# A graph kernel on TensorE: the spread issued one slot earlier, and tile numbers loaded two at a time

## The chip, the cores and the metric

The kernel runs on one core of one Trainium2 chip. The metric is the device time of one execution, in microseconds (us): the median of several runs. A separate execution was taken with the hardware profiler; its rows are what is read below. The engines are TensorE (PE; its weight loads are PEld), VectorE (DVE), ScalarE (ACT), GpSimd (POOL) and SyncE (SP). A letter q behind an engine's name means its sequencer, which runs register work, waits and branches in order with the engine's instructions.

## The reference

Two layers of message passing run over a graph of 12,500 nodes with 64 features and 412,500 edges sorted by `dst`. The first layer takes unit rows of the nodes, and for each head node a softmax over its edges (the weights are normalised edge weights times beta), and adds up the tail rows with these weights. The second layer makes two hops; the logit of an edge is a bilinear form of its head's row, its tail's row and a relation vector that its type (one of 50) picks. Cut to what matters, one hop is:

```
h = concatenate([emb[head], emb[tail]]) @ fc_w.T + fc_b
e = sum(h * relation_emb[edge_type], -1)
e = where(e > 0, e, 0.2 * e)
m = segment_max(e, head);  ex = exp(e - m[head])
w = ex / segment_sum(ex, head)[head]
emb = segment_sum(emb[tail] * w, head) + emb
emb = emb / max(norm(emb), 1e-12)
```

## The kernel before

Edges are sorted on the chip into groups of 128 x 4 (a "quad" of four edges in each partition), such that all edges of one group have their heads in one tile of 128 nodes. There are 960 groups, in 120 chunks of 8. After the sort the kernel makes three passes, p = 0 (the first layer), 1 and 2 (the two hops). Each pass has a tail phase, in which TensorE fetches tail rows by one-hot matmuls and writes them to `tail_rows` in memory, and a head phase, which is what the change touches. Ahead of p = 1 and p = 2 stands a stage that makes tables.

The head phase is one software pipeline over chunks, written out by hand for each engine. Iteration m has eight slots s = 0 to 7, and works in each slot on chunks m, m - 1, m - 2 and m - 3 at once. The loop `ring_loop` holds four iterations in its body (the buffers form a ring of four), so every engine jumps back once in four chunks. Engines are ordered by semaphores alone.

In a slot the engines do the following, and each in the order of its own program:

- TensorE: in slot 2 `logit_rows` (L1807: four transposes of the logits of chunk m - 1; ScalarE copies them to `lg_rows`, L824, which raises `rows_in`). Then `spread` (L1817: one matmul that spreads the logits of one group over all partitions, into bank 2 or 3). Then, in p = 1 and 2 and in even slots, `terms` (L1794: 24 matmuls of two groups of chunk m against the table rows of their head tiles, into bank 0 or 1). Then `sums` (L1851: 12 matmuls that add up the weighted tail rows of one group of chunk m - 3, into bank 5 or 6). In slot 4 `to_edges` (L1830, in p = 0 with L1833: running maxima back to the edges of chunk m - 2).
- VectorE: `head_max` (L1392: the maximum of a spread group over the mask), in odd slots of p = 1 and 2 `select` (L1374: takes the terms of an edge's type), `rests` (L1451: the rest of a weighted row over its upper half), `add` (L1467: adds a group's sums to its tile). At a chunk's end `terms` (L1383) reduces what was selected; in slot 0 stand pieces of the next logits (L1342 first) and type one-hots; in slots 2 to 4 the scan of maxima; in slot 5 `exponents` (L1312), which waits for `to_edges`. In p = 0 it makes one-hots in place of the selection (L1440, L1303).
- GpSimd: `fetch` (L718: an indirect DMA of 128 tail rows of chunk m + 1) and `third` (L708: the third piece of the row whose rest VectorE just made).
- ScalarE: the copy of logit rows, `hide_others` (L834: the mask for `head_max`), `weigh` (L855), and two exponentials.

The waits around the change are these. `spread` of group n waits until `head_max` has read group n - 2 (`c_max`), and for n = 0 until `rows_in` of its chunk. `terms` waits for `select` of two slots' pairs before (`z_sel`), and the chunk's first one for the head one-hots (`h_oh_in`). `sums` waits for the third piece (`third_ready`), and for `add` of two groups before. `rests` and `third` of a group wait for the sums of two groups before (`g_mm`).

The position of a head tile's table rows is a value known on the chip alone. `load_tiles` brings such numbers from the array `head_tile` into registers of TensorE's sequencer by one load instruction (L1752), eight at the head of every chunk; the address steps of `terms` (L1794 on the sequencer) use them. VectorE does the same with one number a slot (L1454).

Of the kernel before, what the change touches and what calls it, by code (L numbers as in the profile page):

```python
# [15 lines left out]
RELS = 50  # L16
NT = -(-NODES // P)
# [17 lines left out]
CH = 8  # L35
# [49 lines left out]
def build(nc, x_d, src_d, dst_d, type_d, weight_d, beta_d, eps_d, rel_d, fcw_d, fcb_d, out_d):  # L85
# [17 lines left out]
    with ctx:  # L103
# [97 lines left out]
        def part(at, size, dt=F32):  # L201
            v = arena[:, at:at + size]
            return v if dt == F32 else v.bitcast(dt)
# [7 lines left out]
        head_tile = part(A_HT, QG + CH, I32)[0:1, :]  # L211
        tail_tile = part(A_TT, P * BLOCKS, I32)[0:1, :]

        php = part(A_PHP, NT * 3 * RELS // 2, BF16)
# [58 lines left out]
        at, stop = 0, A_KEEP  # L273
# [1358 lines left out]
        def _(pe):  # L1632
# [14 lines left out]
            count = banks[6][:, 0:NT]  # L1647
# [100 lines left out]
                                          flat(h)[:, b * P:(b + 1) * P], identity_bf[:])  # L1748
                    ins.then_inc(lo_mm, 1)

            def load_tiles(table, c):
                return nc.values_load_multi_w_load_instructions(  # L1752
                    table[:, bass.ds(c * CH, CH)], engines=[mybir.EngineType.PE], min_val=0, max_val=NT - 1,
                    skip_runtime_bounds_check_because="at most the last tile when made")[1]

            def tail_phase(p):
                width = D if p == 0 else XW
                table = xs0 if p == 0 else xs

                def one(i):  # L1760
                    for u in range(2):
                        c = 2 * i + u
                        tiles = load_tiles(tail_tile, c)
                        if p == 0:
                            pe.wait_ge(t_built, c + 1)
                        else:
                            pe.wait_ge(t_oh_in[u], 16 * (TAIL_ROUNDS * (p - 1) + i + 1))
                        for n in range(CH):
                            grp = CH * c + n
                            at_least(pe, t_evac, QG * p + grp - 7 if not is_int(c, 0) else 0)  # L1770
                            if p:
                                at_least(pe, t_sel, QG * (p - 1) + grp - 7 if not is_int(c, 0) else 0)
                            for r in range(R):
                                for k in range(3):
                                    ins = t.matmul(banks[n][:, r * width:(r + 1) * width],  # L1775
                                                   tail_oh[p][u][:, (n * R + r) * P:(n * R + r + 1) * P],
                                                   table[:, bass.ds(tiles[n] * (3 * width) + k * width, width)],
                                                   start=k == 0, stop=k == 2)
                            ins.then_inc(t_mm, 1)
                pe.wait_ge(t_begin, p + 1)  # L1780
                if p == 0:
                    pe.wait_ge(xs0_in, 16)
                rounds(pe, TAIL_ROUNDS, one)

            def head_phase(p):
                GB, CB, RB = QG * p, CHUNKS * p, CHUNKS // RING * p

                def terms(m, n, u, tiles):
                    zb = QG // 2 * (p - 1)
                    at_least(pe, z_sel, zb + CH // 2 * m + n - 1)  # L1790
                    for gr in (2 * n, 2 * n + 1):
                        for r in range(R):
                            for k in range(3):
                                ins = t.matmul(banks[n % 2][:, ((gr % 2) * R + r) * RELS:((gr % 2) * R + r + 1) * RELS],  # L1794
                                               head_oh[u][:, (gr * R + r) * P:(gr * R + r + 1) * P],
                                               php[:, bass.ds(tiles[gr] * (3 * RELS) + k * RELS, RELS)],
                                               start=k == 0, stop=k == 2)
                    ins.then_inc(z_mm, 1)

# [55 lines left out]

                def one(m, i, u):
                    at = Places(m, i, u)
                    tiles = None
                    if p and at.valid(0):
                        tiles = load_tiles(head_tile, m)  # L1860
                        pe.wait_ge(h_oh_in[u], 16 * (RB - CHUNKS // RING + i + 1))
                    for s in range(CH):
                        if s == 2 and at.valid(1):
                            logit_rows(*at.chunk(1))
                        lag, n = (2, s + 5) if s < 3 else (1, s - 3)
                        if at.valid(lag):
                            spread(m - lag, n, at.ring(lag))
                        if p and s % 2 == 0 and at.valid(0):
                            terms(m, s // 2, u, tiles)
                        if at.valid(3):  # L1870
                            sums(m - 3, s, at.turn(3), at.ring(3))
                        if s == 4 and at.valid(2):
                            if p == 0:
                                pe.wait_ge(h_built, m - 1)
                            to_edges(*at.chunk(2))
# [51 lines left out]
```

## Time and profile before

| what | us |
|---|---|
| runs without profiler (3) | 17254.58, 17259.41, 17263.07 |
| median | 17259.41 |
| profiled execution, whole | 17296.21 |
| its span, first to last instruction | 17294.5 |
| busy in the span: VectorE | 12557.5 |
| TensorE matmuls | 11326.0 |
| GpSimd | 9166.5 |
| ScalarE | 9081.5 |
| head phase, p = 0 (from 6755 us) | 2763 |
| head phase, p = 1 (from 10689 us) | 2711 |
| head phase, p = 2 (from 14500 us) | 2710 |

Busy times of several engines run side by side, so they do not add up to the span. The three head phases are stretches cut by hand at the first and last work of the phase.

### The profile page before, as it was taken

How to read it: one execution, taken by the hardware profiler on the slowest of the kernel's cores; microseconds unless marked ns; L12 is line 12 of the kernel's file. 1: busy time of each engine (PE TensorE's matmuls, PEld its weight loads, DVE VectorE, ACT ScalarE, POOL GpSimd, SP SyncE). 2: the span in 40 equal slices, each digit the busy share in tenths (PEclk: the TensorE clock that was granted, in tenths of full speed). 3: DMA queues.
4: the chain of work that ended last, by engine and by line, in shares of the span. 5: the costliest groups of instructions: out<-in, count | busy, mean ns of one | idle time of the engine just before them, and what ended most of it. 6: DMA issues, size and time to landing. Idle time of an engine off the chain costs nothing.

```text
span 17294.5 us, 484347 instructions
## 1 busy us (share of the span) xinstructions
PE 11326.0 (65%) x137166; PEld 9030.7 (52%) x137167; DVE 12557.5 (73%) x42970; ACT 9081.5 (53%) x30201; POOL 9166.5 (53%) x9997
## 2 busy tenths in 40 slices
PE   4976666766674552555555476777777676777775
PEld 3666666666664551333333476555555575555554
DVE  6777777777773113888888788777777787777777
ACT  0077777777773332555555234555555334555554
POOL 0077777777777776555555001555555002555554
PEclk9978887778876665555555698555555797555555
DMA  1000000000005993555555587444444586444444
GB/s 60 0 3 2 2 2 2 2 2 2 2 2 194 360 367 97 187 185 186 186 187 169 152 280 240 144 144 142 144 143 133 192 278 213 143 142 144 145 144 126
DMA packets 1087008, 2269.86 MB, mean 131 GB/s; under 512 B 281027, under 2 KB 683843, under 8 KB 961092
## 3 DMA queue, kind: packets, MB, share of 16 engines
q1 hardware_dynamic: 811716, 1842.86, 31.3%
q0 software_dynamic: 273536, 407.45, 9.5%
q8 instruction: 631, 10.34, 0.2%
q14 instruction: 1125, 9.22, 0.2%
HBM read 1445.60 MB, written 804.09 MB: 130 GB/s over the span
## 4 chain that ended last, share of the span: by engine, by line
issue 24%; POOL 20%; PE 11%; DVE 3%; ACT 1%; DMA 1%; DVEq 0%; POOLq 0%; SPq 0%; ACTq 0%
POOL arena L718 13%; PE bank L1775 8%; POOL arena L708 7%; PE bank L1851 1%; PE bank L1817 1%; PE bank L1807 1%; DVE arena L1263 1%; DVE arena L1451 1%; ACT arena L811 1%; PE bank L1891 0%; DVEq L1454 0%; DVE arena L1392 0%; PE bank L1886 0%; DMA arena<-emb_rows 0%; POOLq L707 0%
## 5 line engine op out<-in xcount | busy, mean ns | idle before, releaser
L682 POOL DMA_INDIRECT sorted_records<-arena x3232 | 3483.9, 1078 | 1861.5 <-DVE arena L1153 997.3
L718 POOL DMA_INDIRECT arena<-tail_rows,idx_c x2904 | 2867.9, 988 | 2958.7 <-DVE idx_c L1295 2307.4
L1851 PE MATMUL bank<-arena 128*128 128x65 bf16 x34560 | 2383.6, 242 | 2086.7 <-POOL arena L708 1964.1
L1851 PEld LDWEIGHTS bank<-arena 128*128 128x128 bf16 x34560 | 1973.2, 129 | 3047.4 <-issue 1650.2
L708 POOL TENSOR_TENSOR arena<-arena 128x260 bf16<-128x260 f32 x2880 | 1806.3, 627 | 2864.9 <-DVE arena L1451 2823.1
L855 ACT ACTIVATE arena<-arena,expo 128x65 f32<-128x65 f32 x11520 | 3036.8, 335 | 11.7
L1392 DVE CUSTOM_DVE_ANT_0 arena<-bank,arena 128x512 bf16<-128x512 f32 x2880 | 1983.3, 689 | 1110.2 <-PE bank L1817 759.8
L772 ACT ACTIVATE arena<-arena 128x98 bf16<-128x98 bf16 x9696 | 2774.5, 374 | 0.0
L1775 PE MATMUL bank<-arena 128*128 x34560 | 1950.7, 224 | 969.6 <-issue 711.3
L1775 PEld LDWEIGHTS bank<-arena 128*128 128x128 bf16 x34560 | 1869.7, 109 | 1050.9 <-issue 1023.5
L1817 PE MATMUL bank<-lg_rows,pick 24*128 24x512 bf16 x2880 | 1713.2, 595 | 589.8 <-issue 578.5
L811 ACT COPY arena<-bank 128x256 f32<-128x256 f32 x2880 | 1075.4, 373 | 1843.3 <-PE bank L1775 1819.6
L834 ACT ACTIVATE arena<-arena 128x512 bf16<-128x512 bf16 x2880 | 1767.5, 614 | 5.4 <-DVE group_max L1392 5.3
L1727 PE MATMUL bank<-arena 128*128 128x98 f32 x6464 | 1324.7, 338 | 444.3 <-DVE arena L1129 444.3
L824 ACT COPY lg_rows<-bank 24x512 bf16<-24x512 bf16 x360 | 206.6, 574 | 2510.8 <-PE bank L1807 2510.8
L1727 PEld LDWEIGHTS bank<-arena 128*128 128x128 f32 x6464 | 1086.0, 238 | 489.7 <-DVE arena L1129 484.1
L1794 PEld LDWEIGHTS bank<-arena 128*128 128x128 bf16 x23040 | 996.7, 118 | 453.8 <-issue 453.0
L1451 DVE TENSOR_TENSOR arena<-arena 128x260 f32<-128x260 f32 x2880 | 1225.5, 426 | 6.8 <-PE bank L1851 6.1
L694 POOL DMA_INDIRECT arena<-sorted_records,arena x960 | 998.4, 1040 | 353.2 <-issue 342.5
L1794 PE MATMUL bank<-arena 128*128 x23040 | 1123.1, 217 | 42.5 <-DMA arena<-head_one_hots 39.1
L1119 DVE SCALAR_TENSOR_TENSOR arena<-bank,arena 128x128 bf16<-128x128 f32 (+1 forms) x3232 | 1120.7, 412 | 6.4 <-PE bank L1682 6.4
L1263 DVE TENSOR_TENSOR arena<-bank,arena 128x200 f32<-128x200 f32 x1920 | 897.6, 489 | 267.9 <-ACT arena L811 133.9
(271 smaller groups left out, 18407.0 us busy)
## 6 DMA issues: line engine op xcount, KB each, us to landing
tail_rows<-arena SPq DMA_DIRECT2D x360, 1056.0 KB
arena<-tail_one_hots SPq DMA_DIRECT2D x240, 1024.0 KB, 4.9
arena<-head_one_hots SPq DMA_DIRECT2D x240, 1024.0 KB, 6.9
arena<-edge_one_hots SPq DMA_DIRECT2D x960, 256.0 KB, 3.0
arena<-tail_lo_rows SPq DMA_DIRECT2D x120, 1024.0 KB
tail_one_hots<-arena SPq DMA_DIRECT2D x120, 1024.0 KB
arena<-head_lo_rows SPq DMA_DIRECT2D x120, 1024.0 KB
head_one_hots<-arena SPq DMA_DIRECT2D x120, 1024.0 KB, 9.4
```

The lines of the kernel that those rows point to most:

```text
L682: g.indirect_dma_start(out=rec_d, out_offset=bass.IndirectOffsetOnAxis(ap=dest8[k][:, s:s + 1], axis=0), in_=rec8[k][:, 4 * s:4 * s + 4], ...
L708: g.tensor_tensor(row_third[n % 2], row_rest[n % 2], upper(row_rest[n % 2]), ALU.subtract).then_inc(third_ready, 1)
L718: g.indirect_dma_start(out=gin[u * CH + n], out_offset=None, in_=rows_d, in_offset=bass.IndirectOffsetOnAxis(ap=idx_c[u % 2][:, n:n + 1], ...
L772: ins = a.activation(oh_w[b][:, (3 * c + n) * NT:(3 * c + n + 1) * NT], oh_lo[b][:, c * P:c * P + NT], ACT.Copy, scale=w8[b][:, n * GROUP ...
L834: a.activation(mask[n % 4], head_oh[u][:, n * R * P:(n + 1) * R * P], ACT.Copy, bias=NEG, scale=-NEG).then_inc(mask_ready, 1)
L855: ins = a.activation(row, row, ACT.Copy, scale=expo[u % 2][:, n * R + r:n * R + r + 1])
L1392: v.tensor_tensor_reduce(out=junk_max, in0=banks[2 + n % 2][:, 0:R * P], in1=mask[n % 4], scale=1.0, scalar=2 * NEG, op0=ALU.add, op1=ALU.max,
L1727: ins = t.matmul(banks[4 + h][:, (s % 4) * NT:(s % 4 + 1) * NT], lo_t[b][:, s * P:(s + 1) * P], counts[q % 2], start=True, stop=True)
L1775: ins = t.matmul(banks[n][:, r * width:(r + 1) * width], tail_oh[p][u][:, (n * R + r) * P:(n * R + r + 1) * P], table[:, bass.ds(tiles[n] ...
L1794: ins = t.matmul(banks[n % 2][:, ((gr % 2) * R + r) * RELS:((gr % 2) * R + r + 1) * RELS], head_oh[u][:, (gr * R + r) * P:(gr * R + r + 1) ...
L1817: t.matmul(banks[2 + n % 2][:, 0:R * P], pick[:, n * P:(n + 1) * P], lg_rows[u % 2][:], start=True, stop=True).then_inc(c_mm, 1)
L1851: ins = t.matmul(banks[5 + n % 2][:, 0:W0], edge_oh[n // 2][:, (n % 2 * R + r) * P:(n % 2 * R + r + 1) * P], cut, start=r == 0 and k == 0, ...
```

## The change

In the head phase TensorE's order within a slot is altered. The `spread` that stood in slot s is issued in slot s - 1: in slot s TensorE makes the spread that `head_max` takes in slot s + 1. `terms` moves from behind the spread to ahead of it. The sums stay last in the slot (before `to_edges` in slot 4). The order on the other engines is the same as before.

The load of eight tile numbers at the chunk's head is replaced by a load of two ahead of each `terms`, four in a chunk. The tail phase keeps its load of eight.

```diff
-            def load_tiles(table, c):
+            def load_tiles(table, grp, count=2):
+
                 return nc.values_load_multi_w_load_instructions(
-                    table[:, bass.ds(c * CH, CH)], engines=[mybir.EngineType.PE], min_val=0, max_val=NT - 1,
+                    table[:, bass.ds(grp, count)], engines=[mybir.EngineType.PE], min_val=0, max_val=NT - 1,
                     skip_runtime_bounds_check_because="at most the last tile when made")[1]
...
-                        tiles = load_tiles(tail_tile, c)
+                        tiles = load_tiles(tail_tile, c * CH, CH)
...
-                def terms(m, n, u, tiles):
+                def terms(m, n, u):
+                    tiles = load_tiles(head_tile, m * CH + 2 * n)
                     zb = QG // 2 * (p - 1)
                     at_least(pe, z_sel, zb + CH // 2 * m + n - 1)
...
-                                               php[:, bass.ds(tiles[gr] * (3 * RELS) + k * RELS, RELS)],
+                                               php[:, bass.ds(tiles[gr % 2] * (3 * RELS) + k * RELS, RELS)],
...
                     at = Places(m, i, u)
-                    tiles = None
                     if p and at.valid(0):
-                        tiles = load_tiles(head_tile, m)
                         pe.wait_ge(h_oh_in[u], 16 * (RB - CHUNKS // RING + i + 1))
                     for s in range(CH):
                         if s == 2 and at.valid(1):
                             logit_rows(*at.chunk(1))
-                        lag, n = (2, s + 5) if s < 3 else (1, s - 3)
+                        if p and s % 2 == 0 and at.valid(0):
+                            terms(m, s // 2, u)
+
+                        lag, n = (2, s + 6) if s < 2 else (1, s - 2)
                         if at.valid(lag):
                             spread(m - lag, n, at.ring(lag))
-                        if p and s % 2 == 0 and at.valid(0):
-                            terms(m, s // 2, u, tiles)
                         if at.valid(3):
                             sums(m - 3, s, at.turn(3), at.ring(3))
```

## Rows read from the trace of the kernel before

**Rows 1.** Stages: stretch, length; busy (count) PE PEld DVE ACT POOL; clock, DMA.
```profile
6755.00:9518.00 2763.00, 1574.96 (x20640) 1005.93 (x20640) 2236.84 (x7088) 1558.75 (x5164) 1565.21 (x1922) 0.50 0.56 183
9518.00:10689.00 1171.00, 748.12 (x11910) 707.12 (x11910) 941.87 (x1438) 385.10 (x1011) 6.67 (x8) 0.85 0.71 232
10689.00:13400.00 2711.00, 1940.64 (x28228) 1378.22 (x28224) 2073.42 (x6117) 1558.44 (x5162) 1544.28 (x1921) 0.51 0.46 142
14500.00:17210.00 2710.00, 1943.68 (x28249) 1380.54 (x28246) 2077.10 (x6119) 1558.47 (x5162) 1544.78 (x1922) 0.51 0.47 142
```

**Rows 2.** Waits, p = 1: who <- for whom: us in total, times, longest.
```profile
DVE arena L1392 <- PE bank L1817: 263.9, 363, 1.1
...
PEld bank L1794 <- issue: 204.5, 474, 0.8
DVE arena L1392 <- ACT arena L834: 129.6, 130, 1.9
...
DVE at_edges L1312 <- PE bank L1830: 64.5, 119, 1.2
```

**Rows 3.** Timeline of VectorE, one chunk of p = 1: start, us, what [idle before].
```profile
12033.28 0.69 DVE L1392 CUSTOM_DVE_ANT_0 arena<-bank,arena 128x512 bf16<-128x512 f32 x1 [0.17 <-issue]
...
12035.08 0.42 DVE L1451 TENSOR_TENSOR arena<-arena 128x260 f32<-128x260 f32 x1
...
12038.56 0.69 DVE L1392 CUSTOM_DVE_ANT_0 arena<-bank,arena 128x512 bf16<-128x512 f32 x1 [0.88 <-PE bank L1817]
...
12040.86 0.69 DVE L1392 CUSTOM_DVE_ANT_0 arena<-bank,arena 128x512 bf16<-128x512 f32 x1 [0.62 <-PE bank L1817]
...
12045.80 0.26 DVE L1312 TENSOR_REDUCE at_edges<-bank 128x32 f32<-128x96 f32 x1 [0.52 <-PE bank L1830]
12046.52 0.69 DVE L1392 CUSTOM_DVE_ANT_0 arena<-bank,arena 128x512 bf16<-128x512 f32 x1 [0.47 <-PE bank L1817]
...
12050.76 0.69 DVE L1392 CUSTOM_DVE_ANT_0 arena<-bank,arena 128x512 bf16<-128x512 f32 x1 [1.02 <-ACT arena L834]
...
12054.96 0.69 DVE L1392 CUSTOM_DVE_ANT_0 arena<-bank,arena 128x512 bf16<-128x512 f32 x1 [0.17 <-issue]
```

**Rows 4.** Waits in the head phase of p = 0.
```profile
DVE arena L1392 <- PE bank L1817: 202.5, 191, 2.9
```

**Rows 5.** Timelines of TensorE and VectorE, slots 2 and 3, p = 0.
```profile
8066.31 0.63 PE L1807 MATMUL bank<-identity_bf,lg 128*24 128x128 bf16 x4
...
8067.70 0.69 DVE L1392 CUSTOM_DVE_ANT_0 arena<-bank,arena 128x512 bf16<-128x512 f32 x1 [1.48 <-PE bank L1817]
...
8070.11 0.68 DVE L1392 CUSTOM_DVE_ANT_0 arena<-bank,arena 128x512 bf16<-128x512 f32 x1
```

**Rows 6.** Timeline of TensorE in the chunk of rows 3.
```profile
12031.77 0.58 PE L1817 MATMUL bank<-lg_rows,pick 24*128 24x512 bf16 x1 [1.53 <-issue]
...
12036.40 0.84 PE L1851 MATMUL bank<-arena 128*128 128x65 bf16 x12 [1.75 <-POOL arena L708]
12037.17 0.63 PE L1807 MATMUL bank<-identity_bf,lg 128*24 128x128 bf16 x4
12037.73 0.60 PE L1817 MATMUL bank<-lg_rows,pick 24*128 24x512 bf16 x1
12038.26 1.18 PE L1794 MATMUL bank<-arena 128*128 x24
12039.27 0.84 PE L1851 MATMUL bank<-arena 128*128 128x65 bf16 x12
...
12044.74 1.02 PE L1830 MATMUL bank<-run_max,arena 128*128 128x3 bf16 x32
```

**Rows 7.** The page's costliest groups: busy, mean ns | idle before.
```profile
L824 ACT COPY lg_rows<-bank 24x512 bf16<-24x512 bf16 x360 | 206.6, 574 | 2510.8 <-PE bank L1807 2510.8
```

**Rows 8.** Line L1752, loads of eight: count, duration ns min/median/max.
```profile
L1752 PEldq TENSOR_LOAD <-arena x600: 1929/1937/7288, 5416.9 to 17144.9; - x150
```

**Rows 9.** Line L1454, VectorE's loads of one, in the same form.
```profile
L1454 DVEq TENSOR_LOAD <-arena x2880: 297/305/1244, 6789.8 to 17206.9; - x192
```

## The prediction, made before the change was run

> **What bounds the kernel now.** I first read the busy time by stage [rows 1]. The kernel has three head phases of 2763, 2711 and 2710 us (p = 0, 1, 2), and only they contain the changed code. Each runs 120 chunks of 8 slots: the second costs 2711 / 120 = 22.6 us a chunk. VectorE works 2073 of its 2711 us and TensorE 1941, so neither is full: what sets the pace there is a ring of hand-offs. The list of waits [rows 2] says where VectorE stands still: 264 us ahead of L1392 (`head_max`) for L1817, TensorE's `spread`, and 130 us ahead of the same line for ScalarE's mask L834. I count the latter as the spread too: ScalarE makes that mask a slot earlier, and in the timeline the spread's matmul ends at about the same moment.
>
> The timeline of one chunk without a loop jump shows it in place [rows 3]. From `head_max` of slot 0 to the next chunk's it is 54.96 - 33.28 = 21.68 us. `head_max` waits 0.88 in slot 2, 0.62 in slot 3, 0.47 in slot 5, 1.02 in slot 7 and 0.17 in the next slot 0: 3.16 us. One more wait, 0.52, is that of L1312 for `to_edges`. Without all six VectorE would need 21.68 - 3.68 = 18.00 us. The loop jump (once in four chunks, all engines) and the edges of the phase make up the rest, 22.59 - 21.68 = 0.91 us a chunk, which nothing in the change touches.
>
> Why it waits: TensorE makes the spread of slot s just before `head_max` needs it, and behind the sums of slot s - 1. These wait for GpSimd's third piece, which waits for VectorE's `rests`, behind the previous `head_max`. So the ring closes in two slots.
>
> The first phase has the same wait: 202 us [rows 4], nearly all of it one wait in slot 2 (1.48 us in the chunk of [rows 5], times 120 = 178), where the spread stands behind the sums of slot 1.
>
> **Spread one slot earlier.** No instruction is added; each spread is issued ahead of one group of sums that it used to follow, 0.77 us (the starts 36.40 and 37.17 in [rows 6]). TensorE's steps in the head phase issue no DMA, so no queue is moved past: SyncE and GpSimd wait for `g_mm` and `e_mm` as before, for the same counts. The ring now closes in three slots. The spread's own bank wait asks for a `head_max` one slot later than before; that is over before the `rests` for which the sums behind it wait anyway, so it costs nothing unless those sums come early.
>
> One wait becomes tighter: the spread of group 0 of a chunk now comes right behind the transposes of its logit rows, and waits for ScalarE's copy of them, 0.57 us [rows 7]. Queued behind it on TensorE are the sums of slot 2, for which VectorE's `add` and GpSimd's fetch wait. In p = 1, 2 the 24 terms matmuls (1.01 us) lie between and hide it. In p = 0 nothing lies between: transposes to 66.94, copy to 67.51, spread 0.60 to about 68.1 [rows 5, 7]. VectorE comes to that `head_max` at 70.11 - 1.48 = 68.63 at the earliest, so 0.5 us are left; if this cover is gone the price is the copy's 0.57 us a chunk, 69 us. I take the first phase at its whole wait: **202 us**.
>
> **Loads of two.** Now one load of eight numbers stands at each chunk's head: 1.937 us in TensorE's sequencer [rows 8], and TensorE idles 1.53 us there [rows 6]. So the sequencer ran 0.40 us ahead of the array, net of the steps around it. Four loads of two replace it. The trace has none of two: VectorE's load of one is 0.305 us [rows 9]. A straight line through both gives 0.54 us; the bounds are 0.305 (as one) and 1.937 (as eight). I take 0.54, nearer to the load of one, because two is. Less the 0.40 that is hidden it costs 0.14. Then the address steps ahead of the terms come into the open, which lay under the spread before: 204.5 us over 474 times = 0.43 each [rows 2]. So each load exposes x = 0.57 us; where both hide, 0; without any running ahead 0.54 + 0.43 = 0.97; at the load's upper bound 1.54 + 0.43 = 1.97. In slot 2 the transposes (0.56) run above it, and I take x = 0 there.
>
> A rule here speaks against splitting the load. The Trainium skill, page "DMA: Bandwidth & Descriptors", section "Latency and other measured facts", gives such a load a floor of about 600 ns. By it, four would take 2.4 us a chunk against the 2.16 of my line, some 14 to 58 us over 240 chunks. VectorE's 305 ns stays under that floor, so the measurement decides.
>
> **What is late next.** I follow p = 1's ring in the new order, in us after `head_max` of slot 0, by the starts in [rows 3, 6]. Sums of slot 1 start at 36.40 - 33.28 = 3.12 (`rests` at 1.80, then third and hand-offs 1.32). Sums 0.77, transposes 0.56: 4.45. Terms 1.01, spread 0.53, sums 0.77, spread 0.53, sums 0.77: 8.06. Slot 4: x = 0.57, terms 1.01, spread 0.53, sums 0.77: 10.94. `to_edges` to L1312 1.06, and 0.25 (0.72 less its wait of 0.47) to `head_max` of slot 5: 12.25. From there to the next slot 0 54.96 - 46.52 = 8.44, less the waits 1.02 and 0.17: 7.25. In all 19.50 us, against 21.68 before. So VectorE's next wait is L1312 for `to_edges`, some 1.5 us a chunk. TensorE's own sum is below the ring: 1941 / 120 = 16.2 + 4 x 0.57 + 0.91 = 19.4, against 19.50 + 0.91 = 20.41.
>
> **The sum.** 120 x 20.41 = 2449 us in each of the two later phases: 262 + 261 less. With 202 of the first: 725 us. The profiled execution took 17296 us with what lies around its span; 17296 - 725 = 16571. It stands 0.2% over the median of the runs shown, 17259, so the forecast is 16571 x 17259 / 17296 = **16,536 us**, 4.2% faster.
>
> **Rivals.** *VectorE alone sets the pace* (16,175): the loads hide wholly and `to_edges` comes early enough. Then a chunk takes 18.00 + 0.91 us, 442 us less in each later phase, 202 in the first. What could bring it is the clock: TensorE is granted 0.50 and 0.51 in the head phases, hence almost always 1.2 GHz, but 0.85 in the tail and table stretch, where it is busy 64% of the time [rows 1]. With shorter gaps in the head it might go to 2.4 GHz for more of it. Against it: 72% busy at present has not done so. (The Trainium skill, "TensorE: Matmul & The Clock Gate", Part 1, says that the clock follows how busy the engine has been; the tail and head stretches show that busy share alone does not order them.)
>
> *The loads stay in the open* (16,930): the sequencer does not run ahead, x = 0.97 in both slots, so the ring is 18.93 + 1.94 + 0.91 = 21.78 us and each later phase gives 97 us; the first loses its cover of 69. Against it: the 1.53 us gap after a 1.94 us load.
>
> *Slower* (17,625): the price of a load hardly falls with its count. At 1.94 us each x = 1.97, and TensorE's own sum is 16.2 + 7.88 + 0.91 = 25.0 us a chunk: 284 us lost in each later phase, 202 won in the first. It decides from x = 1.59, where the sum eats that gain: a load of 1.56 us. Against it: 0.305 us for one number.
>
> *Nothing changes* (17,259): the idle time that the list puts down to the spread is in truth that of a later arrival, and VectorE waits as long for it. Against it: in [rows 5] the wait ends with the spread.
>
> **Chances.** Forecast 0.54 (its own range 16,400 to 16,700), VectorE alone 0.18, loads in the open 0.14, no change 0.06, slower 0.08. Faster by over 0.2% (about what a measurement of this kernel can tell from no change) is thus 0.86, within it 0.06, slower 0.08. The range takes in the first three: from just under VectorE's bound, 16,150, to 17,000, past the loads' rival.
>
> **What would show it.** Waits of L1392 for L1817 and L834 fall from 394 us to under 100 in the second phase, and from 202 to near 0 in the first; the wait of L1312 for L1830 grows from 65 us [rows 2] to some 180; loads of two take 0.45 to 0.65 us; the gap ahead of the chunk's first matmul, 1.53 us, goes; the head phases take about 2560, 2450 and 2450 us. The forecast is wrong if a load of two takes over 1 us, if L1851's wait for GpSimd grows in place of the spread's, or if the granted clock of the head phases leaves 0.5.

## The result, and the profile after

| | before | after |
|---|---|---|
| median, us (4 runs each) | 17257.0 | 16632.8 |
| lowest and highest | 17252.6, 17263.1 | 16625.0, 16638.3 |
| profiled execution, us | 17296.2 | 16637.4 |
| head phase p = 0, first to last `spread` | 2719.0 | 2609.5 |
| head phase p = 1 | 2680.5 | 2387.6 |
| head phase p = 2 | 2677.1 | 2458.5 |
| chunk without a loop jump, p = 1 | 21.65 | 19.2 |

The ratio is 0.9637, with a 95% interval of 0.9624 to 0.965: 624 us less, where 723 were forecast; 16,633 lies in the forecast's own range. The phases are measured here from the start of the first `spread` to the start of the last, which is free of a choice of edges; the three give 109.5, 292.9 and 218.6 us, together 621. (The two profiled executions differ by 659 us, as the one before stands 39 us over its median; these 38 us lie outside of the head phases.) So all of the gain is in the head phases, but not where the forecast put it (202, 262, 261).

By stage, in the columns of [rows 1]:

```profile
6720.00:9345.00 2625.00, 1571.14 (x20466) 997.45 (x20467) 2301.17 (x7035) 1547.99 (x5125) 1661.53 (x1910) 0.50 0.59 193
10550.00:12950.00 2400.00, 2004.64 (x28080) 1426.50 (x28080) 2042.92 (x6092) 1537.53 (x5129) 1564.51 (x1906) 0.50 0.53 160
14065.00:16535.00 2470.00, 2006.61 (x28034) 1423.82 (x28035) 2050.39 (x6089) 1535.97 (x5122) 1568.74 (x1907) 0.50 0.52 155
```

TensorE's granted clock stays at 0.50, almost always its lower level of 1.2 GHz, though it is now busy 2005 of 2400 us. In the later phases VectorE works about as long as before in less time. In the first it works longer: 2301 us against 2237. That is the first thing the forecast did not have.

The waits of p = 1, to be read beside [rows 2] (line numbers moved by two; L1853 are the sums):

```profile
PE bank L1853 <- POOL arena L708: 217.9, 230, 1.7
...
DVE arena L1392 <- PE bank L1819: 111.5, 118, 2.6
DVE at_edges L1312 <- PE bank L1832: 81.2, 114, 2.3
...
DVE arena L1392 <- ACT arena L834: 11.2, 8, 2.4
```

VectorE's wait for the spread and its mask falls from 394 to 123 us. The wait for `to_edges`, which was to take its place, goes from 65 only to 81. Where the remainder is, one chunk shows. VectorE (from `head_max` of slot 2 to that of the next slot 0; columns as in [rows 3]):

```profile
11589.77 0.68 DVE L1392 CUSTOM_DVE_ANT_0 arena<-bank,arena 128x512 bf16<-128x512 f32 x1
...
11591.99 0.69 DVE L1392 CUSTOM_DVE_ANT_0 arena<-bank,arena 128x512 bf16<-128x512 f32 x1 [0.93 <-PE bank L1819]
...
11597.02 0.26 DVE L1312 TENSOR_REDUCE at_edges<-bank 128x32 f32<-128x96 f32 x1 [0.61 <-PE bank L1832]
...
11604.70 0.69 DVE L1392 CUSTOM_DVE_ANT_0 arena<-bank,arena 128x512 bf16<-128x512 f32 x1 [0.17 <-issue]
```

TensorE in the same stretch, and on to slot 2 of the next chunk:

```profile
11591.16 0.60 PE L1819 MATMUL bank<-lg_rows,pick 24*128 24x512 bf16 x1
11591.70 0.84 PE L1853 MATMUL bank<-arena 128*128 128x65 bf16 x12
11592.47 0.60 PE L1819 MATMUL bank<-lg_rows,pick 24*128 24x512 bf16 x1
11593.00 0.84 PE L1853 MATMUL bank<-arena 128*128 128x65 bf16 x12
11593.65 1.19 PE L1796 MATMUL bank<-arena 128*128 x24
11594.78 0.60 PE L1819 MATMUL bank<-lg_rows,pick 24*128 24x512 bf16 x1
11595.31 0.84 PE L1853 MATMUL bank<-arena 128*128 128x65 bf16 x12
11595.96 1.02 PE L1832 MATMUL bank<-run_max,arena 128*128 128x3 bf16 x32
...
11602.96 1.36 PE L1796 MATMUL bank<-arena 128*128 x24 [0.17 <-issue]
...
11607.79 0.82 PE L1853 MATMUL bank<-arena 128*128 128x65 bf16 x12 [1.63 <-POOL arena L708]
11608.54 0.63 PE L1809 MATMUL bank<-identity_bf,lg 128*24 128x128 bf16 x4
11609.11 1.34 PE L1796 MATMUL bank<-arena 128*128 x24
11610.38 0.60 PE L1819 MATMUL bank<-lg_rows,pick 24*128 24x512 bf16 x1
```

The ring is the one of the forecast: sums of slot 1 late for GpSimd's piece, then transposes, terms, spread, sums, spread, sums, terms and so on without a gap to `to_edges`. But a run of TensorE work that ends in `to_edges` also feeds a spread on its way: that of slot 2 (11591.16) is what `head_max` of slot 3 waits 0.93 us for. So the ring shows as two waits of VectorE, 0.93 and 0.61, where the forecast saw one of 1.5. Ahead of the terms of slot 4 (11593.65) TensorE does not idle at all. In slot 0 the gap is 0.17 where 1.53 stood [rows 6].

The loads of two in p = 1, in the columns of [rows 8]:

```profile
L1753 PEldq TENSOR_LOAD <-arena x474: 530/544/571, 10555.0 to 12919.9; - x158
```

0.544 us for two; the forecast's straight line gave 0.54. The floor of about 600 ns that the prediction took from the Trainium skill ("DMA: Bandwidth & Descriptors", section "Latency and other measured facts") stands above this, and the measurement decides.

In p = 2 something appears that p = 1 does not have: right after each loop jump TensorE stops a second time, inside a group of sums.

```profile
15355.78 1.35 PE L1796 MATMUL bank<-arena 128*128 x24 [4.10 <-issue]
15357.07 0.60 PE L1819 MATMUL bank<-lg_rows,pick 24*128 24x512 bf16 x1
15357.60 0.40 PE L1853 MATMUL bank<-arena 128*128 128x65 bf16 x4
15360.70 0.60 PE L1853 MATMUL bank<-arena 128*128 128x65 bf16 x8 [2.70 <-issue]
```

This happens in 28 of 28 jumps and sums to 77.6 us; p = 1 and both phases of the kernel before have no such stop inside the sums.

### The profile page after: what moved, and what is told of

Its sections match the earlier page's. It is cut to its first block, busy times and chain, and to the rows that moved or that the text cites. A ratio compares the mean times of both kernels' runs of the same rounds, so it can differ in the third digit from the quotient of the medians.

```text
span 16635.6 us, 485820 instructions
## 1 busy us (share of the span) xinstructions
PE 11557.4 (69%) x137166; PEld 9180.2 (55%) x137167; DVE 12609.3 (76%) x42970; ACT 9050.6 (54%) x30201; POOL 9299.3 (56%) x9997
## 4 chain that ended last, share of the span: by engine, by line
issue 21%; POOL 18%; PE 16%; DVE 2%; ACT 1%; DMA 1%; POOLq 0%; DVEq 0%; SPq 0%; ACTq 0%
POOL arena L718 12%; PE bank L1776 8%; POOL arena L708 6%; PE bank L1853 3%; PE bank L1796 2%; PE bank L1819 1%; DVE arena L1263 1%; PE bank L1809 1%; ACT arena L811 1%; PE bank L1892 1%; PE bank L1887 0%; DMA arena<-emb_rows 0%; POOLq L707 0%; ACT arena L883 0%; POOLq L717 0%
## 5 line engine op out<-in xcount | busy, mean ns | idle before, releaser
L718 POOL DMA_INDIRECT arena<-tail_rows,idx_c x2904 | 2940.4, 1013 | 3176.7 <-DVE idx_c L1295 2304.0
L682 POOL DMA_INDIRECT sorted_records<-arena x3232 | 3444.4, 1066 | 1862.4 <-DVE arena L1153 998.5
L1853 PEld LDWEIGHTS bank<-arena 128*128 128x128 bf16 x34560 | 1965.6, 129 | 2717.1 <-issue 1625.9
L1853 PE MATMUL bank<-arena 128*128 128x65 bf16 x34560 | 2404.0, 243 | 1383.8 <-POOL arena L708 1160.5
L708 POOL TENSOR_TENSOR arena<-arena 128x260 bf16<-128x260 f32 x2880 | 1906.2, 662 | 1851.1 <-DVE arena L1451 1801.9
L1776 PE MATMUL bank<-arena 128*128 x34560 | 1943.5, 224 | 969.8 <-issue 673.0
L1776 PEld LDWEIGHTS bank<-arena 128*128 128x128 bf16 x34560 | 1864.7, 109 | 1048.8 <-issue 1023.6
L1392 DVE CUSTOM_DVE_ANT_0 arena<-bank,arena 128x512 bf16<-128x512 f32 x2880 | 1977.8, 687 | 396.4 <-PE bank L1819 261.0
L1796 PE MATMUL bank<-arena 128*128 x23040 | 1248.1, 219 | 323.1 <-issue 277.6
L1796 PEld LDWEIGHTS bank<-arena 128*128 128x128 bf16 x23040 | 1106.6, 119 | 456.4 <-issue 426.5
L1451 DVE TENSOR_TENSOR arena<-arena 128x260 f32<-128x260 f32 x2880 | 1276.5, 443 | 68.9 <-PE bank L1853 68.2
```

Source lines behind the costliest of these rows:

```text
L682: g.indirect_dma_start(out=rec_d, out_offset=bass.IndirectOffsetOnAxis(ap=dest8[k][:, s:s + 1], axis=0), in_=rec8[k][:, 4 * s:4 * s + 4], ...
L708: g.tensor_tensor(row_third[n % 2], row_rest[n % 2], upper(row_rest[n % 2]), ALU.subtract).then_inc(third_ready, 1)
L718: g.indirect_dma_start(out=gin[u * CH + n], out_offset=None, in_=rows_d, in_offset=bass.IndirectOffsetOnAxis(ap=idx_c[u % 2][:, n:n + 1], ...
L1392: v.tensor_tensor_reduce(out=junk_max, in0=banks[2 + n % 2][:, 0:R * P], in1=mask[n % 4], scale=1.0, scalar=2 * NEG, op0=ALU.add, op1=ALU.max,
L1776: ins = t.matmul(banks[n][:, r * width:(r + 1) * width], tail_oh[p][u][:, (n * R + r) * P:(n * R + r + 1) * P], table[:, bass.ds(tiles[n] ...
L1853: ins = t.matmul(banks[5 + n % 2][:, 0:W0], edge_oh[n // 2][:, (n % 2 * R + r) * P:(n % 2 * R + r + 1) * P], cut, start=r == 0 and k == 0, ...
```

## The experiments

The theory from these rows: the order alone makes the gain; the ring through TensorE's slots 1 to 4 still paces p = 1 and 2; p = 2 loses 70 us to its stops at the jumps; the first phase loses some of its gain elsewhere. Ratios are against runs of the kernel before on the same chip. The phases are from the first to the last `spread`. "Steps" are idle semaphore instructions of TensorE; "narrow third" is GpSimd's third piece narrowed to 65 of its 260 columns, which leaves part of that phase's sums out and so serves to price the operation alone.

| kernel | median us | ratio, 95% interval | p = 0, 1, 2 in us |
|---|---|---|---|
| changed kernel | 16632.8 | 0.9637, 0.9624 to 0.965 | 2609.5, 2387.6, 2458.5 |
| order alone | 16578.1 | 0.9609, 0.9594 to 0.9624 | 2616.4, 2384.7, 2390.8 |
| loads alone | 17258.5 | 1.0004, 0.9995 to 1.0013 | 2717.4, 2679.6, 2681.8 |
| order alone, transposes early | 16499.7 | 0.9559, 0.9546 to 0.9573 | 2614.6, 2348.2, 2350.2 |
| the same, terms of slot 2 early | 16742.0 | 0.9703, 0.969 to 0.9716 | 2613.6, 2457.3, 2473.6 |
| changed, 64 steps ahead of p = 2 | 16683.5 | 0.9666, 0.9652 to 0.9679 | 2615.5, 2380.7, 2495.3 |
| changed, 112 steps ahead of p = 2 | 16573.4 | 0.9591, 0.9578 to 0.9604 | 2614.5, 2383.7, 2370.8 |
| order alone, 43 steps ahead of p = 2 | 16640.7 | 0.963, 0.9617 to 0.9643 | 2614.5, 2388.7, 2430.9 |
| changed, transposes early in p = 0 | 16635.7 | 0.9637, 0.9624 to 0.965 | 2615.2, 2382.7, 2459.5 |
| changed, third ahead of fetch in p = 0 | 16645.1 | 0.9644, 0.9631 to 0.9658 | 2624.3, 2385.2, 2456.8 |
| changed, narrow third in p = 0 | 16553.7 | 0.9592, 0.9579 to 0.9605 | 2540.4, 2386.6, 2455.6 |
| before, narrow third in p = 0 | 17219.8 | 0.996, 0.9946 to 0.9974 | 2665.8, 2681.5, 2678.5 |
| changed, narrow third later in p = 0 | 16664.8 | 0.9656, 0.9643 to 0.9669 | 2639.1, 2391.9, 2454.9 |

### The two parts of the change, each alone

Order alone: the changed kernel with one load of eight at the chunk's head.

```diff
-                    tiles = load_tiles(head_tile, m * CH + 2 * n)
...
+                        tiles = load_tiles(head_tile, m * CH, CH)
                         pe.wait_ge(h_oh_in[u], 16 * (RB - CHUNKS // RING + i + 1))
```

> The new order, but with one load of eight at the chunk's head as before. Theory: the order alone brings the whole gain, because at the chunk's head TensorE has 1.6 us to spare in the new order (its sums of slot 1 wait that long for GpSimd), and a load of eight, which idled TensorE for 1.53 us before, fits into it; and the 0.55 us loads of two, which the change puts ahead of the terms in slots 2 and 4, lie on the ring. So 16,540 to 16,660 us, the same as the changed kernel or a little faster, and the chunk without a loop jump takes 18.8 to 19.3 us. Rival: the load at the head is on the path, and taking it apart brought part of the gain, about 1 us a chunk: 16,850 to 16,900 us, with a chunk of 20.2 us.

Loads alone: the kernel before, with four loads of two ahead of the terms and the old order.

> The old order, but with loads of two ahead of each terms. Theory: in the old order the head of a chunk is paced by VectorE (its reduction of 1.81 us), which waits only 0.17 us there; TensorE's gap of 1.53 us is not on the path. So the gap goes and the time stays: 17,200 to 17,320 us. Rival: the gap is on the path, 1.53 us x 240 chunks = 367 us: 16,890 us; a half of it, 17,070.

The order alone makes the whole gain; the loads alone make none (1.0004). The first step of the prediction, that the late spread paces VectorE, is shown. That the split loads cost the difference of 55 us between the order alone and the changed kernel was my reading at this point, and it did not hold (below): p = 1 is as long in both (2384.7, 2387.6), and the difference lies in p = 2.

### Is it still the ring?

In all head phases the transposes of the logit rows were moved from slot 2 to slot 1, between the spread and the sums, where TensorE idled 1.63 us.

```diff
-                        if s == 2 and at.valid(1):
-                            logit_rows(*at.chunk(1))
...
                             spread(m - lag, n, at.ring(lag))
+                        if s == 1 and at.valid(1):
+                            logit_rows(*at.chunk(1))
```

> The new order with one load of eight at the head of each chunk (as in the run with the order alone, 16,578 us), and in all three head phases TensorE's transposes of the logit rows moved from slot 2 to slot 1, between the spread and the sums there. Ring theory (the ring from the head of a chunk passes through the sums of slot 1, the transposes, the terms and the spreads of slots 2 to 4, and then to_edges): the transposes, 0.56 us, go into TensorE's wait of 1.63 us ahead of the sums of slot 1 and leave the ring, which shortens by 0.45 to 0.55 us a chunk in the second and third phases, 240 chunks: 110 to 130 us, so 16,450 to 16,490. Rival (VectorE and GpSimd alone pace these phases by now and the ring no longer passes through TensorE's slot 2): within 15 us of the order alone, 16,565 to 16,595. In the first phase both expect no change.

TensorE around slot 1 of a chunk of p = 1:

```profile
11600.38 0.84 PE L1852 MATMUL bank<-arena 128*128 128x65 bf16 x12
11601.16 0.60 PE L1818 MATMUL bank<-lg_rows,pick 24*128 24x512 bf16 x1
11601.69 0.63 PE L1808 MATMUL bank<-identity_bf,lg 128*24 128x128 bf16 x4
11602.25 0.84 PE L1852 MATMUL bank<-arena 128*128 128x65 bf16 x12
```

A chunk falls from 19.07 to 18.67 us and the two phases by 36.5 and 40.6 us; the median by 78. The ring is shown to pass through TensorE's slot 2, and the rival (unchanged) falls. The size was too high: 110 to 130 us were expected. Of the 0.56 us taken out 0.40 came back; no idle time is left ahead of the sums of slot 1 in this chunk. This version beats both kernels.

Then the eight groups of terms of slot 2 were moved there too.

```diff
-                        if p and s % 2 == 0 and at.valid(0):
+                        if p and s in (0, 4, 6) and at.valid(0):
                             terms(m, s // 2, u, tiles)
...
+                        if p and s == 1 and at.valid(0):
+                            terms(m, 1, u, tiles)
                         if s == 1 and at.valid(1):
```

> As the run before it, with the eight terms groups of slot 2 moved to slot 1 too, ahead of the transposes and thus into the same wait of TensorE. Ring theory: another 1.01 us leaves the ring, of which only so much can be gained as VectorE still waits: with 0.93 us at the head_max of slot 3 and 0.61 us at L1312 the chunk of the changed kernel stood still for about 1.9 us in all, so VectorE's own work sets the pace before the whole 1.5 us are gained. A gain of 200 to 300 us against the order alone: 16,280 to 16,380. Rival (VectorE and GpSimd pace already): 16,565 to 16,595. A third way: 0.56 + 1.01 us fill TensorE's wait of 1.63 us so closely that the sums of slot 1 come late in some chunks, and the gain stays at that of the transposes alone, about 16,460.

It is slower by 242 us than the version with the transposes alone; all three expected outcomes missed. The third way named the mechanism (the sums of slot 1 come late), but not its price. The waits of VectorE in p = 1 show it:

```profile
DVE arena L1451 <- PE bank L1852: 67.6, 126, 1.0
```

With the transposes alone the same wait is

```profile
DVE arena L1451 <- PE bank L1852: 3.9, 10, 0.4
```

`rests` of group 3, which VectorE makes in slot 2, overwrites the buffer that the sums of slot 1 read. Pushed back by the terms, these sums delay `rests`, and with it the next third piece and the next sums. This wait alone is 64 of the 109 us that p = 1 is longer. TensorE's idle time in slot 1 thus had room for 0.56 us, not for 1.6.

### The stops at the loop jumps of p = 2

The changed kernel, with idle steps once ahead of the third head phase (64, then 112):

```diff
+                if p == 2:
+                    for _ in range(64):
+                        pe.sem_inc(pe_begun, 1)
                 head_phase(p)
```

> The changed kernel with 64 more semaphore steps in TensorE's stream, once, ahead of the third head phase: they take a few us in all and do nothing but move the third phase's loop to another place in the instruction stream. Placement theory (the 28 stalls of 2.77 us that TensorE shows in the third phase right after each loop jump come from where the loop starts in the stream): they vanish, the third phase falls by about 70 us from 2458.5 to 2390, and the time to 16,550 to 16,580. Rival (the stalls come with the data, a queue or a phase of the transfers): the phase stays at 2440 to 2470 and the time at 16,620 to 16,645.

> The changed kernel with 112 semaphore steps, not 64, ahead of the third head phase, so that the phase's loop starts 79 instructions behind a boundary of 256, exactly where that of the second phase starts; it started 223 behind in the changed kernel (28 stalls inside the sums, 77.6 us) and 31 behind with 64 steps (28 stalls inside the terms, 121.4 us). Placement theory: the third phase takes what the second takes, 2380 to 2400 us, and the time is 16,550 to 16,580. Rival (something else of the third phase, its data or its transfers, holds TensorE there, and the steps only move the place): stalls of 70 us or more stay, and the time at 16,620 or above.

TensorE's waits in p = 2, of the changed kernel, with 64 steps, and with 112:

```profile
PE bank L1796 <- issue: 133.7, 126, 4.5
PE bank L1853 <- issue: 93.4, 40, 3.3
```

```profile
PE bank L1796 <- issue: 258.6, 157, 5.4
...
PE bank L1853 <- issue: 16.0, 12, 1.6
```

```profile
PE bank L1796 <- issue: 134.9, 132, 4.4
PE bank L1853 <- issue: 16.0, 12, 1.5
```

With 64 steps the stop left the sums and came back, larger, in the terms: the time rose by 50 us where a fall of 70 was expected. With 112 it is gone, and p = 2 takes 2370.8 us, less than p = 1. So the place of the loop in TensorE's instruction stream decides it, not the data. The miss with 64 has a reason in the same count: the first instruction of the loop stands at 223, 31 and 219 of 256 (counted in the built program from TensorE's first instruction, two to a matmul) in the changed kernel, the one with 64 steps and the loads alone, and the stop comes ahead of the 76th, 12th and 80th instruction of it. 223 + 76, 31 + 12 and 219 + 80 all are 43 in a count by 256. I had padded away from one end of my count, but the boundary is at 43: 64 steps brought the loop's start closer to it, 112 moved it to 220 instructions ahead. The closer, the longer the stop: 4.5 us at 12, 2.7 at 76 and 80. What stays the same is when TensorE goes on: 6.1, 6.0 and 5.7 us (medians) after the end of the jump on TensorE's sequencer. The stop is what TensorE's work up to the boundary leaves of that time.

The Trainium skill ("Runtime: NRT & Kernel Launch", section "Instruction fetch mechanics") says that TensorE holds 2048 instructions, refilled in blocks of 256, and that a taken branch to a page that isn't held waits for its fetch. This case agrees: the loops of p = 1 and 2 have 2172 and 2176 instructions, and the jump back takes TensorE's sequencer 3.4 to 4.2 us; that of p = 0 has 1549, and 0.2 us.

The counter-test gives the order alone (loop start at 180) the place of the changed kernel, 223, by 43 steps.

> The order alone, with one load of eight at the head of each chunk, and 43 semaphore steps ahead of the third head phase, so that its loop starts 223 instructions behind a boundary of 256, as in the changed kernel, instead of 180. Placement theory: 28 stalls appear after the loop jumps, the third phase rises by 50 to 80 us and the time from 16,578 to 16,625 to 16,660, that of the changed kernel. Rival (the four loads themselves make the stall): the time stays within 20 us of 16,578.

p = 2 rises by 40 us and the ratio from 0.9609 to 0.963. The stops appear at the same instruction behind the jump, but shorter (1.24 us, in 21 of 28 jumps): less than was expected by the theory, more than by the rival. The same time explains it: here, too, TensorE goes on 6.0 us after the jump's end, but the load of eight, 1.4 us longer than one of two, fills more of it. In the loads alone the same stops (28, 72.6 us) cost nothing, since TensorE had slack there. Compared at good places, the order alone (0.9609) and the changed kernel (0.9591) don't differ by more than their intervals, so splitting the loads neither pays nor costs a measurable amount in all. In p = 1 a chunk without a jump is longer with the split loads (19.23 against 19.07 us in the median), and the one with the jump shorter (22.26 against 22.80), which about cancels.

### The first phase: 110 us, not 202

VectorE's wait went as forecast: that of [rows 4] fell from 202.5 us to 3.9. But VectorE's own instructions grew. Groups of p = 0, before and after (busy us, mean ns):

```profile
L1451 DVE TENSOR_TENSOR arena<-arena 128x260 f32<-128x260 f32 x960 | 408.6, 426 | 1.5 <-PE bank L1851 1.2
...
L1411 DVE TENSOR_TENSOR_SCAN run_max<-arena,run_max,group_max 128x8 f32<-128x8 f32 x120 | 32.1, 268 | 0.0
```

```profile
L708 POOL TENSOR_TENSOR arena<-arena 128x260 bf16<-128x260 f32 x949 | 679.0, 715 | 784.1 <-DVE arena L1451 763.5
...
L1451 DVE TENSOR_TENSOR arena<-arena 128x260 f32<-128x260 f32 x950 | 441.4, 465 | 4.3 <-PE bank L1853 4.1
...
L1411 DVE TENSOR_TENSOR_SCAN run_max<-arena,run_max,group_max 128x8 f32<-128x8 f32 x120 | 69.4, 578 | 0.0
```

These two alone are 70 us. A stretch of one chunk shows where, GpSimd first and then VectorE:

```profile
8046.77 1.62 POOL L708 TENSOR_TENSOR arena<-arena 128x260 bf16<-128x260 f32 x1
...
8049.54 0.63 POOL L708 TENSOR_TENSOR arena<-arena 128x260 bf16<-128x260 f32 x1
```

```profile
8046.70 1.22 DVE L1440 TENSOR_TENSOR arena<-iota_bf,arena 128x1024 bf16<-128x1024 bf16 x1
8047.84 0.84 DVE L1451 TENSOR_TENSOR arena<-arena 128x260 f32<-128x260 f32 x1
...
8049.53 0.68 DVE L1411 TENSOR_TENSOR_SCAN run_max<-arena,run_max,group_max 128x8 f32<-128x8 f32 x1
```

The third piece, 0.62 us by itself, takes 1.62 while VectorE's one-hots of 1.22 run; then `rests` takes 0.84 (0.42 by itself) while the third piece ends; and the scan takes 0.68 (0.23 by itself), as long as the third piece beside it (which of these two started first, 0.01 us apart, can't be told). In the old order such long third pieces (over 0.9 us) do not occur in the middle of this phase; now 9% are. The Trainium skill ("SBUF — State Buffer", section "SBUF: two separate sides") describes a port pair that VectorE and GpSimd share as an exclusive lock, held for a whole instruction; these rows agree, in both directions.

Two small runs came first. In one the transposes of p = 0 stood ahead of the sums of slot 1, so that ScalarE's copy is done early.

> The changed kernel, with the transposes of the logit rows ahead of the sums of slot 1 instead of at the head of slot 2, in the first head phase alone, so that ScalarE's copy is done when the spread of group 0 comes. Theory (the hold by GpSimd): TensorE's wait of 102 us for ScalarE goes, and the time stays within 25 us, 16,608 to 16,658 us, since VectorE did not wait there. Rival (the copy's wait is the shortfall): 80 to 100 us less, 16,535 to 16,555 us.

No change (0.9637): the price for the copy, which the prediction had named as a possible loss, is not the shortfall. In the other GpSimd makes the third piece ahead of the fetch in p = 0.

> The changed kernel, with GpSimd's third piece ahead of its fetch in each slot of the first head phase alone. Theory: the first phase gained only 110 of the 202 us forecast because GpSimd's third piece (0.63 us) now starts together with VectorE's scan (L1411), which then lasts 0.68 instead of 0.23 us, and other short instructions are held as well: 87 us in all. With the third ahead of the fetch the two no longer meet at the scan: L1411 goes back to 0.23 to 0.30 us on average, and the phase is 40 to 90 us shorter: 16,545 to 16,595 us. Rival: the shortfall is TensorE's new wait for ScalarE's copy of the logit rows (0.85 us a chunk, 102 us): then nothing changes, 16,620 to 16,645 us, whatever L1411 does.

The scan still took 586 ns in the mean; the meeting was not removed, so the run says nothing on its price, and what was expected missed. (The time is the one that the rival gave, but the rival's cause, the copy, is refuted by the run before.) Next the operation was narrowed.

```diff
-                    g.tensor_tensor(row_third[n % 2], row_rest[n % 2], upper(row_rest[n % 2]),
+                    wide = W0 if p == 0 else R * W0
+                    g.tensor_tensor(row_third[n % 2][:, 0:wide], row_rest[n % 2][:, 0:wide], ...
```

> The changed kernel, but in the first head phase alone GpSimd makes the third piece of the first 65 of the 260 columns only; the others are set to zero once, so that the third piece of three of four edges is left out of that phase's sums. Its time thus tells what that GpSimd operation costs there, not a better kernel. Theory (VectorE is held in the first phase while GpSimd's L708 runs, which is why the phase fell by 110 us where 202 were forecast): VectorE's scan L1411, now 0.58 us in the mean, falls toward 0.23 to 0.30, VectorE's busy time in the phase falls by 60 to 87 us, and the time to 16,545 to 16,590. Rival (VectorE's longer scans come from something else, such as its own semaphores or the table lookups): scan mean above 0.5 and a time of 16,620 to 16,640.

```profile
L1453 DVE TENSOR_TENSOR arena<-arena 128x260 f32<-128x260 f32 x950 | 414.0, 436 | 13.6 <-PE bank L1855 13.3 <-ACT arena L856 0.3
L709 POOL TENSOR_TENSOR arena<-arena 128x65 bf16<-128x65 f32 x950 | 374.5, 394 | 839.2 <-DVE arena L1453 821.6
L1413 DVE TENSOR_TENSOR_SCAN run_max<-arena,run_max,group_max 128x8 f32<-128x8 f32 x120 | 38.3, 319 | 0.0
```

As the hold would have it, the scan falls to 319 ns and the phase by 69 us. But the narrow operation is also shorter on the way to the sums. The same edit in the kernel before:

> The kernel before, with GpSimd's third piece in the first head phase cut to 65 of 260 columns as in the run on the changed kernel (the third piece of three of four edges is left out of that phase's sums). There it gave 80 us. Theory (in the old order VectorE still stood waiting for the spread when the third piece ran, so being held cost it little): the time falls by 0 to 30 us, to 17,225 to 17,260. Rival (the narrower operation is simply shorter on the way to the sums and gives the same in either order): 17,160 to 17,190.

There it gives 0.4% (0.26 to 0.54), 53 us of the phase, although VectorE's scan (241 ns) and rests (425 ns) hardly move: the theory expected 0 to 30 us and missed. In the old order the way to the sums does count: VectorE's wait for the spread in the phase falls from 201.6 to 153.6 us. The last run keeps the narrow operation and adds delay ahead of it, by semaphore steps, which are no memory work.

```diff
                     pool.wait_ge(rest_ready, GB + CH * m + n + 1)
+                    if p == 0:
+                        for _ in range(12):
+                            pool.sem_inc(lot_begun, 1)
```

> The changed kernel with GpSimd's third piece in the first head phase cut to 65 of 260 columns (the third piece of three of four edges is left out of that phase's sums, as in the earlier run), and 12 semaphore steps of GpSimd ahead of that operation. The narrow operation takes 0.30 us against 0.62; the steps, some 0.02 to 0.03 us each in GpSimd's rows, give back about 0.3 us of delay on the way to the sums, but occupy no memory port. Theory of the hold (VectorE loses time in the first phase since it is held while GpSimd's operation runs): the phase stays near the 2540 us of the narrow kernel, at most 2560, and the time near 16,554. Rival (the third piece lies on the way to the sums, and any delay there lengthens the phase): the phase goes back to 2595 to 2615 us, and the time to 16,610 to 16,635.

```profile
L1416 DVE TENSOR_TENSOR_SCAN run_max<-arena,run_max,group_max 128x8 f32<-128x8 f32 x120 | 27.9, 232 | 0.0
```

VectorE is held no more (232 ns), and yet the phase takes 2639 us, longer than the changed kernel's. The 12 steps took 0.88 us (median) rather than 0.3, so the test overshot and both expectations missed: from the end of `rests` to the end of the third piece the mean is 0.77 us in the narrow kernel, 1.09 in the changed one, 1.59 here. The phase follows: 2540, 2609, 2639. From the narrow to the late kernel that is 99 us for 0.82, about what one third piece a chunk in the ring would give (120 x 0.82 = 98). By that line the full operation's 0.32 us would cost 38 of the 69 us, and 31 would be left for the hold. But VectorE's own account of the phase, taken from the first to the last `spread`, puts the changed kernel off that line (before, changed, narrow; columns of [rows 1]):

```profile
6762.56:9481.59 2719.03, 1560.72 (x20403) 994.09 (x20403) 2205.86 (x7013) 1546.04 (x5118) 1548.59 (x1903) 0.50 0.56 185
```

```profile
6727.46:9336.94 2609.48, 1566.24 (x20392) 993.64 (x20392) 2292.89 (x7005) 1544.48 (x5112) 1653.42 (x1900) 0.50 0.59 193
```

```profile
6715.76:9256.16 2540.40, 1569.49 (x20391) 993.55 (x20392) 2211.91 (x7005) 1543.90 (x5110) 1359.92 (x1900) 0.50 0.61 198
```

From the kernel before to the changed one VectorE's idle time falls by 196.6 us (513.2 to 316.6), nearly the forecast's 202, and its work grows by 87.0; the difference is the phase's 109.5. In the changed kernel VectorE waits only 11.1 us for other engines in the whole phase, so the way to the sums costs it next to nothing, and VectorE itself sets the pace. In the late kernel these waits are 99.3 us: there the third piece does lie on the way. Narrowing takes 81.0 us off VectorE's work and adds 11.9 of idle time: the 69 us are the hold. That the added work comes from GpSimd's operation is thus shown; that the shared port is what holds VectorE is read from the rows above, and no run tests the port by itself.

## Why the prediction was right, and where it was off

- **The late spread paces the head phases, and the order cures it.** Shown: the order alone gives 0.9609, the loads alone nothing.
- **The first phase gains its whole wait, 202 us.** Mis-sized; it gained 110. The wait did go (idle time fell by 196.6 us), but the step took VectorE's other instructions as fixed. With the wait gone they run beside GpSimd's third piece more often and take 87.0 us more, which is nearly all of the shortfall of some 92; with that operation narrowed 81.0 of these go. Narrowing it in both kernels raises the order's gain only from 110 to 125 us (2665.8 to 2540.4), since in the old order the narrow operation also shortens the wait that the change removes, from 201.6 to 153.6 us. The named risk, ScalarE's copy, cost nothing.
- **A load of two takes 0.54 us:** measured 0.544. **It exposes x = 0.57 us in slot 4, and 0 in slot 2:** wrong; the terms of slot 4 take 1.12 us up to the next start in the median of p = 1, with the order alone as well, so x is 0 there. In slot 2 they take 1.28 against 1.11, so 0.17, and at the chunk's head the gap is 0.17. But for that the sequencer gets through load and address steps while the array still works off the matmuls ahead.
- **The ring: 19.50 us a chunk.** Measured 19.2. The path is as drawn; from `head_max` of slot 0 to the sums of slot 1 it is 11607.79 - 11604.70 = 3.09 (forecast 3.12). Against the 0.57 that did not come, the terms take longer than 1.01 up to the next start: 1.27 in slot 2 (11609.11 to 11610.38), 1.13 in slot 4. The remaining wait was put wholly on L1312 (some 180 us); it is 81 there and 123 ahead of L1392, since the same chain feeds the spread of slot 2.
- **The loop jump "which nothing in the change touches".** This term failed in p = 2. Between first and last `spread` a chunk took 22.31 in the mean before and 21.65 without a jump, so 0.66; after, 20.49 and 19.2, so 1.29. The change made TensorE's stream longer, the loop slid to within 76 instructions of a block boundary, and 28 stops of some 2.8 us followed. In p = 1 the term is unchanged, 0.70 against 0.69.
- **The sum.** p = 1 gained 30.9 us more than forecast, p = 2 42.4 less and p = 0 92.5 less: 104 less in all, as 621 is to 725. The total is nearer than its parts, since the first of these makes up for some of the others.
- **The rivals.** No load of two took 1 us (the longest 0.571); TensorE's wait for GpSimd ahead of the sums did not grow (in p = 2 it fell from 441 to 217 us); the clock stayed. In p = 1 and 2 VectorE alone does not set the pace: removing 0.56 us from TensorE's part still gained 0.40 a chunk.

## What to carry to other kernels

When engines hand work round in a ring, look for the place in another engine's idle time that a step of the ring fits into, and check which buffer that idle time protects: 0.56 us moved into a wait gained 78 us, and 1.01 us more in the same wait lost 242. Don't count a removed wait as gained whole; ask what the freed engine will now run beside. And before crediting or blaming an edit for a few tens of microseconds in a loop longer than the instruction memory, shift the loop by some idle instructions: here the place alone was worth up to 125 us in one phase.

## What the runs showed of the hardware that was not expected

- In loops of over 2100 TensorE instructions the place of the loop start against a count of 256 decides a second stop after each jump: none at 220 instructions ahead of the boundary, at 119 (the order alone) three of 0.6 us in the phase, 2.7 us at 76 and 80, 4.5 us at 12. TensorE goes on 5.7 to 6.1 us after the jump's end in all kernels with such stops. Of the same kernel p = 2 took 2458.5, 2495.3 and 2370.8 us.
- Two numbers load in 0.544 us on TensorE's sequencer, eight in 1.937 [rows 8], one on VectorE's in 0.305 [rows 9]; behind queued matmuls the loads of two were hidden but for 0 to 0.17 us.
- A VectorE scan of 128 x 8 takes 0.23 us alone and 0.68 beside a GpSimd operation; a GpSimd operation of 0.62 us takes 1.62 beside a VectorE one of 1.22.
- A semaphore step on GpSimd costs 0.07 us in a run of 12 (0.88 in all), though single ones show 0.02 us of their own.
